# Queries and keys of a causal attention kernel evicted for both heads at once, with copies by DMA to place the halves

### What is the reference?

```python
# x (4, 1024, 128); H = 16 heads of D = 64; E = 128
xn = layernorm(x)
q = einsum('bse,hde->bhsd', xn, Wq) + bq
k = einsum('bse,hde->bhsd', xn, Wk) + bk
v = einsum('bse,hde->bhsd', xn, Wv) + bv
scores = where(causal, -inf, einsum('bhsd,bhtd->bhst', q, k) / sqrt(D))
z = einsum('bhst,bhtd->bhsd', softmax(scores) / sqrt(D), v).reshape(b, s, H * D)
g = silu(xn @ quantize_int4(kernel) + bias + (xn @ a) @ b)
out = x + (z @ proj) * g
```

### What was edited?

A qk bank is evicted by one instruction of 128 partitions on ScalarE and one on VectorE, both heads at once; the bias tile is laid out to match. Head 0 then lies in partitions 0 to 63 and head 1 in 64 to 127, of QA, KA, QB and a new tile KL. Nine DMA copies of 256 KB per unit put the parts where the stacked matmuls want them; some wait for earlier ones, as they overwrite what those read. Keys are projected before queries. The first maximum now waits for the copies of the low key part and of head 0's queries. All order tables are new; only some of their lines are shown.

```diff
--- before.py
+++ after.py
@@ -53,97 +53,101 @@
+WHICH = (1, 1, 0, 0)
...
 AT = {
     "pe": {
...
-        "max": (-9.99, -9.84, -8.71, -8.49, -7.37, -6.65, -6.65, -6.11, -5.47, -5.2, -5.02, -4.7, -3.66, -2.13,
-            -1.77, -1.25, 0.54, 1.26, 1.9, 2.05, 3.29, 4, 4.68, 4.81),
+        "max": (-8.99, -8.99, -8.77, -8.77, -8.24, -7.58, -6.86, -6.02, -5.85, -5.54, -5.16, -5.15, -3.94, -2.27,
+            -2.27, -1.89, 1.27, 1.89, 2.32, 3.05, 3.05, 3.84, 4.65, 5.32),
...
-        "qk": (-20.55, -16.97, -15.34, -10.49),
+        "qk": (-22.61, -21.44, -16.17, -15.55),
...
     "act": {
...
-        "qk": (-20.19, -14.38, -12.75, -11.68),
+        "qk": (-20.53, -20.01, -16.56, -14.54),
...
     "dve": {
...
-        "qk_lo": (-18.96, -15.86, -13.58, -11.12),
+        "qk_lo": (-21.71, -21.31, -17.38, -16.04),
...
     "sp": {
-        "qk": (-47.55, -47.39, -37.63, -36.66),
-        "neg_max": (-31.33, -26.3),
-        "out": (24.49,),
+        "qk": (-32.35, -17.16, -17.07, -14.57),
+        "lo": (-10.25, -10.25, -10.13, -5.09),
+        "neg_max": (-4.57, 12.77),
+        "out": (43.31,),
...
@@ -193,7 +197,7 @@
 def attention_kernel(nc, x, Wq, bq, Wk, bk, Wv, bv, proj, kern, bias, lora_a, lora_b, out):
     x_t = x.rearrange("b (t p) e -> p (b t) e", p=P)
     w_rows = [w.rearrange("h d e -> (h d) e") for w in (Wq, Wk, Wv)]
-    b_cols = [w.rearrange("h d -> d h") for w in (bq, bk)]
+    b_cols = [w.rearrange("(c h) d -> (h d) c", h=2) for w in (bq, bk)]
     bv_cols = bv.rearrange("h d -> d h")
     ctx = ExitStack()
@@ -211,13 +215,14 @@
         wT_lo = sb("wT_lo", [P, HP, 2, P], F32R)
         wvT_hi = sb("wvT_hi", [P, HP * P], F32R)
         wvT_lo = sb("wvT_lo", [P, HP * P], F32R)
-        b_all = sb("b_all", [D, 2, H])
+        b_all = sb("b_all", [P, 2, HP])
         bv_col = sb("bv_col", [P, H])
         pj = sb("pj", [P, HP * E])
         QA = sb("QA", [P, 2, 2, S], F32R)
         KA = sb("KA", [P, 2, 2, S], F32R)
-        QB = sb("QB", [D + 1, 2, 2, S], F32R)
+        QB = sb("QB", [P, 2, 2, S], F32R)
+        KL = sb("KL", [P, S], F32R)
         KB = sb("KB", [D + 1, 2, 2, S], F32R)
         V1 = sb("V1", [P, 2, T, 2 * QUAD, D + 1], F16)
         V2 = sb("V2", [P, 2, T, 2 * QUAD, D], F16)
@@ -279,7 +284,7 @@
         probs_ready = sem("probs_ready", 2 * NPC)
         p_hi_ready = sem("p_hi_ready", 2 * NPC)
         v1_ready = sem("v1_ready", T)
-        hi_ready = sem("hi_ready", 4 * 2)
+        hi_ready = sem("hi_ready", 4)
         zT_copied = sem("zT_copied", 2)
         w_hi_ready = sem("w_hi_ready", 1)
         wv_hi_ready = sem("wv_hi_ready", 1)
@@ -309,8 +314,11 @@
         g_low_ready = sem("g_low_ready", 1)
         g_den_ready = sem("g_den_ready", 1)
-        qA_filled = sem("qA_filled", 1, weight=16)
-        kB_filled = sem("kB_filled", 1, weight=16)
+        qA0_filled = sem("qA0_filled", 1, weight=16)
+        qA1_filled = sem("qA1_filled", 2, weight=16)
+        qB_filled = sem("qB_filled", 1, weight=16)
+        kA_filled = sem("kA_filled", 2, weight=16)
+        kB_filled = sem("kB_filled", 3, weight=16)
         max_row = [sem(f"max_row{h}", 1, weight=16) for h in range(2)]
         out_written = [sem(f"out_written{par}", 1, weight=16) for par in range(2)]
@@ -379,17 +387,38 @@
             def item(kind, u, n):
                 par = u % 2
+                def copy(to, what, name):
+                    inc(sp.dma_start(to.bitcast(F32), what.bitcast(F32)), name)
+
                 if (kind, n) == ("qk", 1):
+                    wait(sp, hi_ready, u, 2)
+                    copy(KA[0:D, par, 1, :], KA[D:P, par, 0, :], kB_filled)
+                    copy(KB[0:D, par, 1, :], KA[D:P, par, 0, :], kB_filled)
+                    copy(KB[0:D, par, 0, :], KA[0:D, par, 0, :], kB_filled)
+                elif (kind, n) == ("lo", 1):
+
+                    wait(sp, lo_ready, u, 2)
+                    wait(sp, kB_filled, u, 3)
+                    copy(KA[D:P, par, 0, :], KL[0:D, :], kA_filled)
+                    copy(KA[D:P, par, 1, :], KL[D:P, :], kA_filled)
+                elif (kind, n) == ("qk", 3):
+
                     wait(sp, hi_ready, u, 4)
-                    inc(sp.dma_start(QA[D:P, par, :, :].bitcast(F32), QA[0:D, par, :, :].bitcast(F32)), qA_filled)
-                elif (kind, n) == ("qk", 3):
-
-                    wait(sp, hi_ready, u, 8)
-                    inc(sp.dma_start(KB[0:D, par, :, :].bitcast(F32), KA[0:D, par, :, :].bitcast(F32)), kB_filled)
+                    copy(QA[0:D, par, 1, :], QA[D:P, par, 0, :], qA1_filled)
+                    copy(QA[D:P, par, 1, :], QA[D:P, par, 0, :], qA1_filled)
+                elif (kind, n) == ("lo", 3):
+
+                    wait(sp, lo_ready, u, 4)
+                    wait(sp, qA1_filled, u, 2)
+                    copy(QA[D:P, par, 0, :], QA[0:D, par, 0, :], qA0_filled)
+                    copy(QB[0:D, par, 1, :], QB[D:P, par, 0, :], qB_filled)
                 elif kind == "neg_max":
                     wait(sp, neg_max_ready, u, n + 1)
+                    if n == 0:
+
+                        wait(sp, qB_filled, u, 1)
                     inc(sp.dma_start(QB[D:D + 1, par, n, :].bitcast(F32), neg_max[:, n, :].bitcast(F32)), max_row[n])
                 elif kind == "w" and u + 2 < HP:
@@ -512,13 +541,10 @@
                                              scale=v_scale[:, 0:1]), v1_ready)
                 elif kind == "qk":
-                    which, half = n // 2, n % 2
+                    which, half = WHICH[n], n % 2
                     wait(act, turn_ready[kind], u, n + 1)
-                    for h in range(2):
-                        dst = (QA, KA)[which][0:D, par, h, half * HALF:(half + 1) * HALF]
-                        head = u % HP * 2 + h
-                        inc(nc.scalar.activation(dst, turn_bank(turn)[h * D:(h + 1) * D, :], ACT.Identity,
-                                                 bias=b_all[:, which, head:head + 1]), hi_ready)
+                    inc(nc.scalar.activation((QA, KA)[which][:, par, 0, half * HALF:(half + 1) * HALF], turn_bank(turn)[:, :],
+                                             ACT.Identity, bias=b_all[:, which, u % HP:u % HP + 1]), hi_ready)
                 elif kind == "zT_copy":
                     wait(act, turn_ready["zT"], u, n + 1)
@@ -660,17 +686,18 @@
                     row_max(u, n)
                 elif kind == "qk_lo":
-                    which, half = n // 2, n % 2
+                    which, half = WHICH[n], n % 2
                     cols = slice(half * HALF, (half + 1) * HALF)
-                    wait(dve, hi_ready, u, 2 * (n + 1))
-                    for h in range(2):
-                        hi = (QA, KA)[which][0:D, par, h, cols]
-                        lo = (QB[0:D, par, h, cols], KA[D:P, par, h, cols])[which]
-                        ins = nc.vector.scalar_tensor_tensor(out=lo, in0=turn_bank(("qk", u, n))[h * D:(h + 1) * D, :],
-                                                             scalar=b_all[:, which, u % HP * 2 + h:u % HP * 2 + h + 1],
-                                                             in1=hi.bitcast(F32),
-                                                             op0=ALU.add, op1=ALU.subtract)
+                    wait(dve, hi_ready, u, n + 1)
+                    if which and half == 0:
+
+                        wait(dve, kA_filled, u, 0)
+                    ins = nc.vector.scalar_tensor_tensor(out=(QB[:, par, 0, cols], KL[:, cols])[which],
+                                                         in0=turn_bank(("qk", u, n))[:, :],
+                                                         scalar=b_all[:, which, u % HP:u % HP + 1],
+                                                         in1=(QA, KA)[which][:, par, 0, cols].bitcast(F32),
+                                                         op0=ALU.add, op1=ALU.subtract)
                     inc(ins, lo_ready)
                 elif kind == "v2":
@@ -763,7 +790,9 @@
                         wait(pe, max_row[h], u, 1)
                         if h == 0:
-                            wait(pe, kB_filled, u, 1)
+                            wait(pe, kB_filled, u, 3)
+                        else:
+                            wait(pe, qB_filled, u, 1)
                         if u == 0 and h == 0:
                             pe.wait_ge(s["fixed_ready"], 6)
@@ -773,7 +802,7 @@
                         keys, queries = slice(j * P, (j + 1) * P), slice(s0 * P, (s0 + w) * P)
                         dst = ps[:, at:at + w * P]
                         mm(dst, KA[:, par, h, keys], QA[:, par, h, queries], start=True, stop=False)
-                        last = mm(dst, KB[:, par, h, keys], QB[:, par, h, queries], start=False, stop=True)
+                        last = mm(dst, KB[0:D + 1, par, h, keys], QB[0:D + 1, par, h, queries], start=False, stop=True)
                         at += w * P
                     inc(last, scores_ready)
                 elif kind == "pv":
```

(74 more changed lines are left out.)

### What did one profiled run look like?

How to read it: one execution, slowest core, us unless ns; L and a number is a source line. 1 busy time by engine, 2 the same in 40 slices (tenths; PEclk the granted TensorE clock), 3 DMA queues, 4 the chain that set the end, 5 groups by cost and what they waited for, 6 DMA issues and landing times.

```text
span 1013.3 us, 31504 instructions
## 1 busy us (share of the span) xinstructions
PE 969.0 (96%) x11553; PEld 813.3 (80%) x11553; DVE 820.2 (81%) x2186; ACT 897.3 (89%) x1779; POOL 873.2 (86%) x1202
## 2 busy tenths in 40 slices
PE   2899998999999998999999999999999999999996
PEld 2578887888888886888888888788888888888875
DVE  4888896888888896888888897788888888888861
ACT  2589997999999997999999999899999999999984
POOL 4078899888989889999888899988898988899996
PEclk9799999999999999999999999999999999999998
DMA  4222211222121222121222212122211122222110
GB/s 105 43 49 43 49 32 25 51 52 46 28 42 26 67 47 45 23 46 26 47 46 46 51 39 46 25 47 46 46 29 41 31 41 47 46 47 46 28 23 6
DMA packets 24073, 42.29 MB, mean 42 GB/s; under 512 B 6752, under 2 KB 19824, under 8 KB 19824
## 3 DMA queue, kind: packets, MB, share of 16 engines
q1 hardware_dynamic: 23920, 40.28, 19.0%
HBM read 4.36 MB, written 2.10 MB: 6 GB/s over the span
## 4 chain that ended last, share of the span: by engine, by line
PE 84%; POOL 7%; DVE 4%; issue 3%; DMA 1%; ACT 1%; SPq 0%; POOLq 0%; ACTq 0%; DVEq 0%
PE bank L806 21%; PE bank L825 14%; PE bank L775 14%; PE bank L776 12%; PE bank L860 5%; PE bank L753 5%; PE bank L754 4%; PE bank L755 4%; POOL p_lo L435 4%; PE bank L854 2%; POOL xn L462 2%; DVE bank L606 1%; DVE KA L670 1%; PE bank L848 1%; POOL probs L476 0%
## 5 line engine op out<-in xcount | busy, mean ns | idle before, releaser
L435 POOL TENSOR_TENSOR p_lo<-probs,p_hi 128x512 f16<-128x512 f32 (+1 forms) x640 | 672.4, 1067 | 24.6 <-ACT p_hi L504 22.2
L493 ACT ACTIVATE probs<-bank 128x512 f32<-128x512 f32 (+1 forms) x640 | 346.1, 551 | 49.6 <-PE bank L776 30.8
L504 ACT ACTIVATE p_hi<-probs 128x512 f16<-128x512 f32 (+1 forms) x640 | 356.6, 582 | 8.0 <-POOL probs L476 6.8
L806 PEld LDWEIGHTS bank<-V,p_hi 128*128 128x128 f16 x5120 | 246.5, 98 | 85.6 <-issue 63.9
L806 PE MATMUL bank<-V,p_hi 128*128 128x65 f16 (+1 forms) x5120 | 293.9, 195 | 2.6 <-POOL p_lo L435 2.5
L606 DVE CUSTOM_DVE_ANT_0 bank<-bank,causal 128x128 f32<-128x128 f32 (+3 forms) x512 | 252.1, 497 | 41.7 <-PE bank L825 16.6
L775 PE MATMUL bank<-QA,KA 128*128 128x512 f32 (+3 forms) x768 | 280.6, 374 | 2.4 <-ACT probs L493 1.7
L806 PE MATMUL bank<-V,p_lo 128*128 128x65 f16 x2560 | 276.4, 194 | 0.0
L825 PE MATMUL bank<-KA,QA 128*128 128x512 f32 (+3 forms) x768 | 264.7, 372 | 9.8 <-DVE out_sb L715 3.9
L776 PE MATMUL bank<-QB,KB 65*128 65x512 f32 (+3 forms) x768 | 267.4, 348 | 0.0
L806 PEld LDWEIGHTS bank<-V,p_lo 128*128 128x128 f16 x2560 | 236.7, 98 | 0.0
(11 more groups left out here) (101 smaller groups left out, 1033.0 us busy)
## 6 DMA issues: line engine op xcount, KB each, us to landing
QA<-QA SPq DMA_DIRECT2D x32, 512.0 KB, 4.2
KB<-KA SPq DMA_DIRECT2D x32, 512.0 KB, 4.5
x_sb<-in_L_attn_x_dram SPq DMA_DIRECT2D x4, 512.0 KB, 5.9
out_dram<-out_sb SPq DMA_DIRECT2D x32, 64.0 KB, 4.2
QB<-neg_max SPq DMA_DIRECT2D x64, 4.0 KB
w_nat<-in_L_attn_Wq_dram SPq DMA_DIRECT2D x8, 64.0 KB, 3.5
w_nat<-in_L_attn_Wk_dram SPq DMA_DIRECT2D x8, 64.0 KB, 3.1
wv_all<-in_L_attn_Wv_dram SPq DMA_DIRECT2D x1, 512.0 KB, 5.0
```

Source lines behind the costliest of these rows:

```text
L435: inc(pool.tensor_tensor(out=p_lo[:, n % PART_SLOTS, P:P + cols], in0=probs[:, n % SLOTS, 0:cols], in1=p_hi[:, n % PART_SLOTS, P:P + cols] ...
L493: inc(nc.scalar.activation(probs[:, n % SLOTS, 0:cols], score_ps[n % 2][:, 0:cols], ACT.Exp, scale=1.0 / SCALE), probs_ready)
L504: inc(nc.scalar.activation(p_hi[:, n % PART_SLOTS, P:P + cols], probs[:, n % SLOTS, 0:cols], ACT.Copy), p_hi_ready)
L806: last = mm(dst if v.shape[-1] == D + 1 else dst[:, 0:D], p, v, start=first, stop=x == len(products) - 1 and (j == i or j == i + 1), skip_ ...
```

### How long did it take before?

| | |
|---|---|
| measured | 1016.0 us (1014.91 to 1017.63) |
| profiled execution | 1014.98 us, span 1013.3 us |
| TensorE matmul busy | 969.0 us (96%) |
| ScalarE busy | 897.3 us (89%) |
| GpSimd busy | 873.2 us (86%) |
| VectorE busy | 820.2 us (81%) |
| mean granted clock | 0.985 |
| DMA moved | 42.29 MB; queue q1 19.0% of 16 engines |

### What did the forecast say?

TensorE was taken to bound the kernel, with 84% of the chain of waits. The terms summed as 1016 - 5 - 16 + 4 = 999 us; the prediction was 1000 us, between 978 and 1027 us.

### Did it help?

Run time went up by 5.0%.

The changed kernel takes 1066.2 us (1065.41 to 1066.92), the kernel before 1015.5 us in the same runs: a ratio of 1.0495, 95% interval 1.0476 to 1.0514. It is 5% slower.

A forecast was written before the change was run, and what follows sets the result against it.

The forecast's parts named there:

- A 128-partition eviction costs what one of 64 does: Evictions on ScalarE and VectorE: the same 683 and about 747 ns, freeing 87 and 96 us of these engines.
- The freed time of both engines and the new order: VectorE's eviction on the chain gives -5 us; earlier exponentials, splits and maxima give -16 us for 32 units.
- the start: Start of the kernel: one more copy hop is exposed, partly hidden by the value matmuls, +4 us.
- nearly off the path: Chain of waits: VectorE has 4%, ScalarE 1%; the VectorE eviction has 1%, 10 us, of which half goes.
- The copies of the steady part fall in the time of the previous unit: Key and query copies, about 4.2 us each, fall in the previous unit's time; no cost in the sum.
- Two copies in a row are exposed only at the start: Keys and queries pass two copies before the first maximum; only the start exposes one more hop, +4 us.
- The strongest way to the other side: TensorE's maxima wait for the queries' second copy, delaying the maxima row: 1 us per unit, about 1030 us; slower 0.28.

### Why was the prediction wrong?

The prediction was a gain of 1.6%, 1016 to 1000 us, within 978 to 1027. The kernel took 1066.2 us.

**The main cause.** Head 1's row of negated maxima, a DMA of 4 KB, is issued just behind four copies of 256 KB for the next unit. It is issued 0.85 us after VectorE has made it instead of 0.03, and lands 4.2 us after its issue instead of 1.8 (medians). The first score matmul of head 1 waits for it, 52.2 us in 30 waits. With the copies at an eighth of their bytes from the third unit on, and nothing else changed, the wait was 1.3 us and the time 996.9 us; with only the four copies ahead of the row short it was 998.5 us. So those four copies cost some 68 us, against 19 us that the rest of the change wins.

**What the 69 us consist of.** From the kernel with all copies at an eighth to the changed one the span grows from 995.2 to 1063.7 us, 68.5 us. TensorE's busy time grows by 20.2 us (950.3 to 970.5) for the same 11553 matmuls, so its idle time grows by 48.3 us, and the waits for the row by 50.9 us (1.3 to 52.2). The 20.2 us are mostly the clock: the mean granted clock is 0.971 instead of 0.985, so lost time at full speed is 0.029 x 1063.7 = 30.8 us instead of 0.015 x 995.2 = 14.9 us, 15.9 us more, of which 14.4 us lie in TensorE's busy time; the other 5.8 us of busy time are not explained. The clock fell at 9 of the 30 stalls for the row, among them the five of 2.8 us and more, and as at 594 to 600 us: 0.50, the level of 1.2 GHz, right after TensorE had been idle for 2.2 of 3 us.

**Step by step.**

- A 128-partition eviction costs what one of 64 does: right. ScalarE 685 ns against 683, VectorE 748 against 749.
- The freed time of both engines and the new order give 21 us, the start costs 4: the net is about right, 17 us forecast and 19 us measured with all copies short, and so is the start, where TensorE waits 5.7 us for the first queries instead of 1.7. But the size of the gain is right by luck. ScalarE and VectorE were taken as nearly off the path; with all copies short and the evictions again in two, the kernel took 1082.5 us, 86 us more, and with the new tables on the old evictions and copies 1075.8 us, 60 us more than before. So the halved evictions are worth some 86 us in the new order and the new order without them loses 60, and the 19 us are what is left of two large terms. In this order every unit waits for evictions unless they are halved. The old order hid the long evictions and the new one does not.
- The copies of the steady part fall in the time of the previous unit, and so cost nothing: this step failed. Of the DMA engines it gave only the mean busy share, 19% going towards 40% (33.3% measured). The copies come in a burst: from 588 to 594 us the share is 0.98 and 1.01. They do fall in the previous unit's time, but so does that unit's own row for head 1, which TensorE needs about 3.2 us after its issue (the median with all copies short, where it hardly waits). The price of this meeting was put at nothing in the sum, and it is 69 us.
- Two copies in a row are exposed only at the start: right for the order as built, where TensorE waits 5.7 us for the queries, once. But it depends on the early issue of those copies. With the row issued ahead of the copies TensorE waited 85.1 us for the queries and the kernel took 1117.9 us.
- The strongest way to the other side, maxima that wait for the queries' second copy, was named in part: it had both that copy and the delayed row on the same queue. It priced them at 1 us a unit beyond the gain, 1030 us. The row alone cost 2.1 us a unit (68.5 us over 32 units), three tenths of it as longer busy time of TensorE.

**What could have been read beforehand.** In the kernel before, head 1's row is issued at 574.48 us and lands at 576.29 us, and TensorE starts its score matmul at 576.66 us: the margin is 0.4 us, and 0.3 us in the median of the units. The kernel's waits already had this line (0.6 us, 2 times). The new table of the DMA queue puts four copies of the next unit ahead of exactly this transfer: in the scale in which a unit is 20, and counted from the row's own unit, two stand at 5.4 and two at 9.8, and the row at 12.8. The sum should have charged the row with the bytes around it: 1 MB at the 235 GB/s that the changed kernel shows in its full stretch takes 4.5 us, and in the kernel before one copy of 512 KB took 4.2 us. In a unit of the changed kernel whose four copies are issued from 585.88 us on and whose row at 588.91 us, the copies are thus not through before 590.4 us at the earliest, 1.5 us after the row's issue, and two further copies join them at 590.32 and 590.85 us.

### What carries over to other kernels?

A mean DMA share says nothing about a burst: before adding copies, find the small transfer that a matmul waits for, measure how long after its issue it is used, and look at what the new order issues just ahead of it. Neither of the two moves tried here, ahead of all the copies and to a queue of ScalarE's, made the kernel faster; on the other queue the row still met full DMA engines. It follows, though no run here built it, that bulk copies belong in a stretch in which no such transfer is due, and that a chain of two copies needs its own room as well.

An order table is part of the change that it was made for. Take the two apart by experiment: the tables alone made this kernel 60 us slower, and and together with the halved evictions, and with all copies cut to an eighth of their bytes, they made it 19 us faster.

### What did the runs show of the hardware?

Copies inside SBUF of 64 partitions by 4 KB fill all 16 DMA engines (share 0.98 to 1.01) at 212 to 235 GB/s. A transfer of 4 KB landed 4.2 us after its issue behind 1 MB of such copies on the same queue, 3.6 us on another queue beside them, 2.6 us behind one copy of 512 KB, and 1.8 us with the engines idle (medians of head 1's 32 rows in each kernel).

An eviction of a PSUM bank of 512 columns took the same time for 128 partitions as for 64: 685 and 683 ns on ScalarE, 748 and 749 ns on VectorE.

A stall of TensorE can cost more than itself: one of 2.2 us was followed by 6 us at a granted clock of 0.50, and the 16 matmuls of the projection took 3.57 us in the chain there, against 1.86 us in a unit where the clock did not fall.
